# The output of a recurrent loop: two halves of TensorE for its products, and the bias on GpSimd

### What does this kernel compute?

```python
def step(carry, tgt):
    s, c, alpha = carry
    ...                                       # alpha_new: attention weights over the context
    g = jnp.einsum('bt,btd->bd', alpha_new[:, 0], hbatch)
    y = jnp.tanh(g @ L_gy_w.T + L_gy_b + s @ L_sy.T) @ L_yy_w.T + L_yy_b
    ...                                       # s_next, c_next
    return ((s_next, c_next, alpha_new), y)
...
x = x + jnp.tanh(g_xattn[0]) * ys             # ys: y of all steps; 64 hidden, 512 output features
x = x + jnp.tanh(g_ffn[0]) * L0_ffn(layernorm(x))
```

### What does the change do?

The two halves of the projection go to output partitions 0 to 63 and 64 to 127 of one bank, their matmuls alternate, and one tanh serves both. `yg` then holds the first four tiles' hidden features on partitions 0 to 63 and the last four tiles' on 64 to 127. The output matmuls contract 64 rows, one of a pair on rows 0 to 63 and the other on rows 64 to 127, into different banks, and four banks are in use. The row of ones is gone. GpSimd multiplies the bias by the gate in step 4, and adds it to one tile of `xres` in each of the steps 8 to 15. The bias comes spread over 128 partitions by a load of its own.

```diff
-        gyb = sb("gyb", [HS, 1])
-        yyT = sb("yyT", [HS + 1, H])
+        gyb = sb("gyb", [P, 1])
+        yyT = sb("yyT", [P, H])
+        ybias = sb("ybias", [P, H])
...
-        yg = sb("yg", [HS + 1, NTOK])
+        yg = sb("yg", [P, 512])
+        YORDER = [(i, h) for i in range(4) for h in range(2)]
...
-                  (lens_i[:, :], a["lens"]), (lsyT[UP, :], a["lsyT"]), (gyb[:, :], a["gyb"]), (yyT[:, :], a["yyT"]),
+                  (lens_i[:, :], a["lens"]), (lsyT[UP, :], a["lsyT"]), (gyb[:, :], a["gyb"]), (yyT[:, :], a["yyT"]), (ybias[:, :], a["ybias"]),
...
-            link(v.memset(yg[HS:HS + 1, :], 1.0))
...
-            for i in range(NT):
-                v.wait_ge(s["y_mm"], i + 1)
-                ins = v.scalar_tensor_tensor(xres[:, i, :], bank[i % 2][:, :], gates_g[:, 0:1], xres[:, i, :], ALU.mult,
-                                             ALU.add)
-                ins.then_inc(s["x1_rdy"], 1)
-                if i > 0:
-                    v.wait_ge(s["x1_rdy"], i)
-                    tile_stats(i - 1)
+            for n, (i, h) in enumerate(YORDER):
+                v.wait_ge(s["y_mm"], n + 1)
+                v.scalar_tensor_tensor(xres[:, 4 * h + i, :], bank[4 * (i % 2) + h][:, :], gates_g[:, 0:1], xres[:, 4 * h + i, :],
+                                       ALU.mult, ALU.add).then_inc(s["x1_rdy"], 1)
+                if n > 0:
+                    v.wait_ge(s["x1_rdy"], n)
+                    tile_stats(4 * YORDER[n - 1][1] + YORDER[n - 1][0])
             v.wait_ge(s["x1_rdy"], NT)
             tile_stats(NT - 1)
...
                 keep(l)
+                if l == 4:
+                    g.tensor_scalar(ybias[:, :], ybias[:, :], gates_g[:, 0:1], None, ALU.mult).then_inc(s["ybias_rdy"], 1)
+                if 8 <= l < 8 + NT:
+                    g.wait_ge(s["ybias_rdy"], 1)
+                    g.tensor_tensor(xres[:, l - 8, :], xres[:, l - 8, :], ybias[:, :], ALU.add)
             keep(L - 1)
...
-            for n in range(2):
-                c.wait_ge(s["yg_mm"], n + 1)
-                c.activation(yg[0:HS, n * 512:(n + 1) * 512], bank[2 + n][0:HS, :], ACT.Tanh,
-                             bias=gyb[:, 0:1], scale=yscale[0:HS, 0:1]).then_inc(s["yg_rdy"], 1)
+            c.wait_ge(s["yg_mm"], 2)
+            c.activation(yg[:, :], bank[2][:, :], ACT.Tanh, bias=gyb[:, 0:1], scale=yscale[:, 0:1]).then_inc(s["yg_rdy"], 1)
...
+            yb = [bank[2][n * HS:(n + 1) * HS, :].rearrange("p (l b) -> p l b", b=B) for n in range(2)]
+            rows = [slice(n * 32, (n + 1) * 32) for n in range(2)]
             for n in range(2):
-                rows = slice(n * 32, (n + 1) * 32)
-                yb = bank[2 + n][0:HS, :].rearrange("p (l b) -> p l b", b=B)
-                t.matmul(yb, lsyT[UP, :], shist[UP, rows, :], start=True, stop=False)
-                for j in range(8):
-                    for k in range(2):
-                        for x in range(2):
-                            ins = t.matmul(yb[:, :, 2 * j:2 * j + 2], cwh[:, k, j, 4 * HS:NG], ahist[:, rows, x, 2 * j:2 * j + 2], start=False,
-                                           stop=(j == 7 and k == 1 and x == 1))
-                ins.then_inc(s["yg_mm"], 1)
-            for i in range(NT):
-                t.wait_ge(s["yg_rdy"], i // 4 + 1)
-                if i >= 2:
-                    t.wait_ge(s["x1_rdy"], i - 1)
-                t.matmul(bank[i % 2][:, :], yg[:, i * P:(i + 1) * P], yyT[:, :], start=True, stop=True).then_inc(s["y_mm"], 1)
+                t.matmul(yb[n], lsyT[UP, :], shist[UP, rows[n], :], start=True, stop=False)
+            for j in range(8):
+                for k in range(2):
+                    for x in range(2):
+                        for n in range(2):
+                            ins = t.matmul(yb[n][:, :, 2 * j:2 * j + 2], cwh[:, k, j, 4 * HS:NG], ahist[:, rows[n], x, 2 * j:2 * j + 2],
+                                           start=False, stop=(j == 7 and k == 1 and x == 1))
+                            if j == 7 and k == 1 and x == 1:
+                                ins.then_inc(s["yg_mm"], 1)
+            t.wait_ge(s["yg_rdy"], 1)
+            for i, h in YORDER:
+                if i >= 2 and h == 0:
+                    t.wait_ge(s["x1_rdy"], 2 * (i - 1))
+                t.matmul(bank[4 * (i % 2) + h][:, :], yg[h * HS:(h + 1) * HS, i * P:(i + 1) * P], yyT[h * HS:(h + 1) * HS, :],
+                         start=True, stop=True).then_inc(s["y_mm"], 1)
...
-        "gyb": v["L0_xattn_L_gy_b"].reshape(HS, 1),
-        "yyT": np.concatenate([v["L0_xattn_L_yy_w"].T, v["L0_xattn_L_yy_b"].reshape(1, H)], 0),
+        "gyb": np.tile(v["L0_xattn_L_gy_b"].reshape(HS, 1), (2, 1)),
+        "yyT": np.tile(v["L0_xattn_L_yy_w"].T, (2, 1)),
+        "ybias": np.broadcast_to(v["L0_xattn_L_yy_b"].reshape(1, H), (P, H)),
```

More of the change, by code:

```diff
@@ L304, in build @@
         yg_mm yg_rdy y_mm x1_rdy out_done st_rdy stat_rdy
-        qk_rdy v_rdy as_mm  smx_rdy am_rdy aexp_rdy at_mm aT_rdy ao_mm ao_used attb_mm att_x exp_in""".split()
+        qk_rdy v_rdy as_mm  smx_rdy am_rdy aexp_rdy at_mm aT_rdy ao_mm ao_used attb_mm att_x exp_in ybias_rdy""".split()
         names += "mx_xt_rdy mx_up_mm mx_up_rdy mx_down_rdy mx_th_rdy mx_z_rdy mx_zt_mm mx_zt_rdy".split()
```

### Where does the old version spend its time?

One profiled execution on the slowest core, in us unless ns is written; L12 is line 12 of the kernel. 1 busy time (PEld: TensorE's weight loads), 2 busy tenths in 40 slices (PEclk: granted clock), 3 DMA queues, 4 the chain that ended last, 5 costly groups with the idle time before them and its releaser, 6 DMA issues.

```text
span 1306.5 us, 36488 instructions
## 1 busy us (share of the span) xinstructions
PE 1056.6 (81%) x14640; PEld 658.2 (50%) x14640; DVE 708.5 (54%) x2417; ACT 411.1 (31%) x1244; POOL 188.7 (14%) x361
## 2 busy tenths in 40 slices
PE   5777777777777777794199999999947767889998
PEld 3577777777777777752133333333423333335543
DVE  6655555555555555545544444443958885635535
ACT  2322222222222222211034444442147762115531
POOL 0000000000000000000011111112722310012222
PEclk8755555555555555557599999999979998889999
DMA  8000000000000000011464347353600004038744
GB/s 230 3 3 3 3 4 3 3 3 3 3 3 3 3 3 4 3 50 65 152 234 138 129 139 249 114 191 124 185 24 1 0 1 161 25 138 286 270 128 122
DMA packets 35700, 104.65 MB, mean 80 GB/s; under 512 B 6038, under 2 KB 6422, under 8 KB 32855
## 3 DMA queue, kind: packets, MB, share of 16 engines
q1 hardware_dynamic: 17366, 56.29, 12.9%
q0 software_dynamic: 8960, 29.37, 7.6%
q10 hardware_dynamic: 9216, 16.78, 3.4%
HBM read 79.32 MB, written 23.10 MB: 78 GB/s over the span
## 4 chain that ended last, share of the span: by engine, by line
PE 47%; DVE 22%; issue 16%; ACT 8%; DMA 4%; SPq 1%; POOL 1%; POOLq 0%; DVEq 0%; ACTq 0%
PE bank L1330 12%; PE bank L1194 10%; PE bank L1346 6%; PE bank L1215 4%; PE bank L1265 3%; ACT region L1079 2%; PE bank L1205 2%; PE bank L1318 2%; DMA work<-hid_d,tli 2%; DVE region L515 2%; PE bank L1171 2%; DVE xres L800 2%; ACT prob L992 2%; ACT tg L995 2%; DVE gsum L566 1%
## 5 line engine op out<-in xcount | busy, mean ns | idle before, releaser
L1330 PE MATMUL bank<-region,work 128*64 x512 | 197.2, 529 | 6.0 <-POOLq L905 6.0
L1333 PE MATMUL bank<-region,work 128*64 128x512 f32 (+1 forms) x512 | 197.0, 529 | 0.0
L771 DVE COPY region<-region 128x512 f32 (+1 forms) x256 | 94.9, 380 | 121.0 <-PE bank L1333 91.4
L1194 PE MATMUL bank<-va,region 128*16 128x2 f32 x4096 | 126.3, 167 | 20.8 <-ACT region L990 20.8
L1194 PEld LDWEIGHTS bank<-va,region 128*16 128x16 f32 x4096 | 119.3, 103 | 39.4 <-ACT region L990 37.9
L1171 PE MATMUL bank<-al,region 128*128 128x16 f16 x2080 | 115.9, 175 | 22.6 <-DVE al L562 18.9
L1171 PEld LDWEIGHTS bank<-al,region 128*128 128x128 f16 x2080 | 105.5, 104 | 31.8 <-DVE al L562 27.3
L909 POOL DMA_INDIRECT work<-hid_d,tli x64 | 60.9, 951 | 374.3 <-PE bank L1318 241.0
L1330 PEld LDWEIGHTS bank<-region,work 128*64 128x64 f32 x512 | 66.2, 139 | 95.8 <-issue 85.1
L1173 PE MATMUL bank<-al,region 128*128 128x16 f16 x2080 | 106.8, 174 | 0.0
L990 ACT ACTIVATE region<-region 128x112 f32<-128x112 f32 (+1 forms) x320 | 73.3, 282 | 96.4 <-DVE region L536 96.4
(11 more groups left out here) (240 smaller groups left out, 1697.4 us busy)
## 6 DMA issues: line engine op xcount, KB each, us to landing
region<-in_w SPq DMA_DIRECT2D x16, 1024.0 KB, 5.3
region<-in_w SPq DMA_DIRECT2D x32, 512.0 KB, 5.0
y_d<-work ACTq DMA_DIRECT2D x64, 256.0 KB, 2.5
hid_d<-hid SPq DMA_DIRECT2D x16, 256.0 KB, 3.8
region<-in_w SPq DMA_DIRECT2D x16, 256.0 KB, 5.7
region<-in_s SPq DMA_DIRECT2D x3, 1024.0 KB, 4.9
xres<-in_x SPq DMA_DIRECT2D x8, 256.0 KB, 4.0
region<-comb_d SPq DMA_DIRECT2D x2, 1024.0 KB, 10.0
```

The lines of the kernel that those rows point to most:

```text
L771: v.tensor_copy(lane_up[m][:, c, :], wexp[m][0][:, bass.ds(at, 1), c, :].rearrange("p x n -> p (x n)")).then_inc(s["mx_up_rdy"], 1)
L1194: ins = t.matmul(EB[0:B, 2 * u:2 * u + 2], th[:, u * B:(u + 1) * B], va2[:, :], start=False, stop=(u == NU - 1))
L1330: t.matmul(bank[2 + b.par][0:mo.TG, 0:2 * I], xgT[b.par][:, c, 0:mo.TG], up[:, bass.ds(at, 1), c, :].rearrange("p x n -> p (x n)"), start= ...
L1333: t.matmul(bank[2 + b.par][mo.TG:P, 0:2 * I], xgT[b.par][:, c, mo.TG:P], lane_up[m][:, c, :], start=(c == 0), stop=(c == HC - 1)).then_inc ...
```

### How fast was the old version?

| | |
|---|---|
| time, median of 3 runs | 1309.04 us (1308.19 to 1310.52) |
| profiled execution | 1308.34 us, span 1306.5 us |
| mean granted TensorE clock (share of full speed) | 0.754 |
| granted clock from 560 to 590 us | 0.50 |
| busy share of the span: PE, DVE, ACT, POOL | 81%, 54%, 31%, 14% |
| first matmul of the output, last statistics of `xres` done | 567.31 us, 590.95 us |
| tanh of one half of the tokens (L1000, ACT) | 0.77 us |

### What happened to the run time?

New time over old: 0.9963, so close to no change.

| | before | after |
|---|---|---|
| time, median | 1310.52 us (1308.19 to 1312.12, 9 runs) | 1305.57 us (1300.04 to 1307.38, 9 runs) |
| ratio to before, 95% interval | | 0.9963 (0.9949 to 0.9976) |
| profiled execution, span | 1308.34, 1306.5 us | 1305.88, 1303.8 us |
| mean granted clock | 0.754 | 0.753 |
| start of the loop | 47.39 us | 48.34 us |

A forecast was written before the change was run, and what follows sets the result against it. TensorE bounded the output before (23.6 us), VectorE after: 3.84 + 0.97 + 1.75 + 0.3 + 10.8 = 17.7 us, 5.9 us less. It predicted 1303.1 us, between 1299.5 and 1306.8.

The forecast's parts named there:

- The second half's projection leaves the path (3.84 us): Projection after the loop: matmuls on different column halves overlap, so about 3.84 us leave the path.
- One tanh comes to stand alone (0.97 us): Between projection and output tiles: one tanh of 0.77 us, with about 0.2 us of hand-over, is no longer hidden.
- Row halves overlap like column halves: Output matmuls: two tiles on different row halves take the 1.75 us of one; no row of the profile showed it.
- VectorE becomes the limit, at 1.35 us a tile: Output tiles: VectorE's addition (0.66 us) and statistics (0.69 us) set the pace, 10.8 us for eight tiles.
- Without row pairs only about 3 us are saved: Output tiles: if row halves do not overlap, TensorE still sets the pace and about 3 us are saved; no separate chance.
- The clock: Output after the loop: the prediction mentions no clock change and takes its matmul times from the trace before.
- 1.75 + 0.3: Start of the output: 1.75 us for two output tiles, plus 0.3 us for the first result, ahead of VectorE's 10.8 us.
- GpSimd's additions cost nothing: Loop steps' ends: eight bias additions of 1.04 us each fit where GpSimd idles some 3 us, at no cost.
- the case in which they hold up VectorE: Loop: additions delay VectorE fully, the loop grows by 8.3 us, kernel at 1311.4 us; chance of any slower result 0.05.
- The new 256 KB load costs nothing: Ahead of the loop: the load meets VectorE's wait of 1.8 us on ScalarE; nothing was counted for it.
- Nothing changes behind the output: After the last statistics: the prediction counts no gain or loss; its 5.9 us saving lies wholly in the output.

### Why the prediction held, and which steps of it missed

The main cause: with the products laid on two halves of TensorE the loop's output took 16.4 us and, in a second trace, 17.1 us from the first projection to the last statistics, against 23.6 us in both traces of the kernel before. The kernel became 0.37% faster, 1305.6 us, where 1303.1 us and a range of 1299.5 to 1306.8 were forecast; a second comparison gave 0.53% (0.9929 to 0.9965). That it is the pairs was shown by taking them away: with neither column pairs nor row pairs, but with the bias still on GpSimd and all else as changed, the time was 1.0009 of the kernel before's (0.9998 to 1.0020). The column pairs of the projection carry most of it: without them, and with the row pairs of the output tiles, the time was 0.9989 of the kernel before's (0.9978 to 0.9999); with them and without the row pairs it was 0.9970 (0.9956 to 0.9984).

- *The second half's projection leaves the path (3.84 us).* It held. Projecting both halves took 3.97 us, where they took 7.71. With row pairs alone and the projection's halves one after the other the output took 20.8 us.
- *One tanh comes to stand alone (0.97 us).* It held: 0.86 us from the projection's last matmul to the first output matmul.
- *Row halves overlap like column halves.* It held: with the clock low but for the last 0.6 us, three pairs of tiles took 5.17 us, 1.72 us for two tiles, where one took 1.75. The Trainium skill, "TensorEngine Tiling (Array Packing)", section "Key Properties", says that different tiles of the array load weights and multiply in parallel; the trace agrees with that.
- *VectorE becomes the limit, at 1.35 us a tile.* It became the limit, but the term was mis-sized: 1.25 us was measured, 0.8 us less for eight tiles. The sum began 0.65 us before its statistics, and these began 0.60 us before the next sum, while their record is 0.68 us long: the end of a record runs beside the start of the next. The forecast took a record's full length from a place where VectorE was waiting. The pace was to be had from the kernel before: eight statistics in a row ahead of the loop took 4.76 us there, 0.60 us each, and with the 0.66 us from a sum to its statistics that makes 1.26 us.
- *Without row pairs only about 3 us are saved.* That was the forecast's other case, in which TensorE sets the pace. With column pairs alone the time was 3.9 us less (1305.8 against 1309.7 us), near that figure, but by luck: TensorE did not set the pace, and the output, 16.9 us, was 6.8 us shorter. VectorE paused only once, for 0.35 us, since the clock had risen behind the column pairs and gave the first tiles at 0.86 us each, and since the fourth and the fifth tile, on different row halves, still overlapped. Either a pair or the higher clock is enough to keep ahead of VectorE; without column pairs and without row pairs the first four tiles stood 1.71 us apart again.
- *The clock.* The forecast kept it at 0.50 throughout. It rose during the output in each kernel with pairs, 4 to 13 us behind the first projection, which made the time from the first output matmul to VectorE's first sum 0.7 us shorter in one trace of the changed kernel than in the other (1.47 and 2.13 us, where 1.75 + 0.3 were forecast).
- *GpSimd's additions cost nothing.* It held, though they took 1.27 us each and not 1.04. The loop took 519.8 and 520.0 us with them, 520.0 us with the bias left out, and 519.9 us in the kernel before. VectorE's instructions beside an addition lasted 0.45, 0.39, 0.38 and 0.62 us, as without one, and a step with an addition took 8.09 us like the others, so the case in which they hold up VectorE, 8.3 us, did not come. The Trainium skill, "GPSIMD Engine Reference", section "Specifications", says that GpSimd contends with VectorE where VectorE reads two operands from SBUF or works in a two-port mode. VectorE's four here take one of their two tiles from PSUM, and the trace agrees with it as far as they go; no run here puts an addition beside an instruction with both tiles in SBUF.
- *The new 256 KB load costs nothing.* No cost was found: the loop began at 46.5 to 48.3 us in five traces with it, at 47.6 us without it, and at 47.4 and 47.7 us in the kernel before. But VectorE's wait for the loads grew from 0.8 and 0.9 us to between 1.7 and 3.1 us (1.2 us without the load), and in two of the five traces the wait for ScalarE behind it, 1.8 us in the kernel before, was gone.
- *Nothing changes behind the output.* This step missed, as far as the times go. The output became 7.3 and 6.6 us shorter, more than the 5.9 us forecast, and the time less, by 4.9 us (3.1 to 6.7) and, in the second comparison, 5.7 us. In all six comparisons with the kernel before (the changed kernel twice, and the four kernels with one or both kinds of pair or the bias taken out) the median time gained 0.9 to 2.9 us less than the output; this is an estimate, as each output was traced once. So about 2 us seem to be lost elsewhere, and neither the pairs nor the bias's load is needed for it. Where they are lost is not shown. A part was seen in the traces: the clock rose during the output and fell again, and the transposes behind it took 7.0 us in both traces of the changed kernel, against 6.3 and 6.6 us, at a clock that was low for longer. From the last statistics to the end the kernel before took 715.6 and 718.5 us, the changed one 719.3 and 720.6 us, and the other four 716.0 to 718.9 us; traces of one kernel differ by up to 3 us, so it stays open how much of this comes back every time. So the nearness of 1303.1 us rests in part on two errors that met: too long an output, and no loss behind it.

### What carries over to other kernels?

Where matmuls use half of TensorE's rows or columns, put the other half's work beside them, and work out at once which engine sets the pace then: here VectorE, so that the second kind of pair added little to the first. Take that engine's pace from the distances of starts in a stretch where it does not wait. Work that frees a row of the contraction, such as a bias, can go to an engine that idles in a long loop, if the trace shows that the loop's own instructions keep their durations beside it.

### What did the runs show of the hardware?

- A long stretch of work went by at the lower clock. In the kernel before TensorE worked from 567.3 to 589.0 us without a pause, on half of the columns and then on 65 rows, and the granted clock stayed at 0.50. With the column pairs in place it rose 4 to 9 us behind their first, in four traces. In the kernel with column pairs but without row pairs it fell again at 574.1 us, 2.2 us into a run of single tiles on one row half that had begun after an idle stretch of 0.9 us, and rose at 577.5 us, after two tiles on different row halves had overlapped. Without column and row pairs it rose only at 585.1 us, after such an overlap as well. What in these stretches brought the rise was not isolated. The Trainium skill, "TensorE: Matmul & The Clock Gate", section "What's actually happening", says that the low rate is the default and that activity releases it. In the 21.7 us of the kernel before, work without a pause did not release it, and the measurement decides.
- GpSimd multiplied a tile of 128 x 512 by one scalar per partition in 1.57 us, and added two such tiles in 1.27 us: the instruction with one tile as input was the slower one.
